# Storing a 125-row output tile as 112 rows on one DMA queue and 13 rows on another

**Profile.** One profiled execution on the slowest core, in us unless ns is written; L12 is line 12 of the kernel. 1 busy time (PEld: TensorE's weight loads), 2 busy tenths in 40 slices (PEclk: granted clock), 3 DMA queues, 4 the chain that ended last, 5 costly groups with the idle time before them and its releaser, 6 DMA issues. The chain is left out here.

```text
span 1120.7 us, 13038 instructions
## 1 busy us (share of the span) xinstructions
PE 806.3 (72%) x3455; PEld 573.4 (51%) x3456; DVE 564.6 (50%) x1326; ACT 218.0 (19%) x470; POOL 473.8 (42%) x429
## 2 busy tenths in 40 slices
PE   3534467621787777877777399798999799289994
PEld 2423356511455555554666144344666577279971
DVE  7874444413688888885364232642333237622222
ACT  3342122100122222222432000011211233111110
POOL 1677777775878777875102730403000003500000
PEclk9665555555899889899555599999999899579997
DMA  9222233234644555541741594412600304556502
GB/s 232 80 103 100 103 108 108 106 109 134 162 136 130 138 135 142 140 125 32 282 161 32 150 365 155 146 40 108 230 0 1 151 1 164 160 207 253 178 11 91
DMA packets 75777, 146.01 MB, mean 130 GB/s; under 512 B 17765, under 2 KB 43223, under 8 KB 72541
## 3 DMA queue, kind: packets, MB, share of 16 engines
q1 hardware_dynamic: 47289, 81.93, 22.6%
q0 software_dynamic: 22656, 44.21, 12.8%
q10 hardware_dynamic: 5748, 18.96, 5.0%
HBM read 94.97 MB, written 50.04 MB: 129 GB/s over the span
## 5 line engine op out<-in xcount | busy, mean ns | idle before, releaser
L185 POOL DMA_INDIRECT work<-hv_dram,we x176 | 207.6, 1180 | 62.1 <-issue 53.3
L179 POOL DMA_INDIRECT rec_dram<-we,posI x168 | 171.3, 1020 | 77.8 <-issue 41.1
L502 PE MATMUL PS<-we 128*125 128x500 bf16 x528 | 136.1, 370 | 71.7 <-DVE we L424 46.3
L502 PEld LDWEIGHTS PS<-we 128*125 128x125 bf16 x528 | 77.8, 150 | 114.8 <-DVE we L424 48.0
L506 PE MATMUL PS<-we 128*125 128x257 f32 x352 | 117.4, 418 | 25.3 <-DVE we L437 25.1
L471 PE MATMUL PS<-work 128*128 128x128 f32 x336 | 76.3, 409 | 58.7 <-DVE work L319 46.9
L471 PEld LDWEIGHTS PS<-work 128*128 128x128 f32 x336 | 71.0, 313 | 69.3 <-DVE work L319 54.0
L424 DVE TENSOR_SCALAR we<-iota_h,we 128x1250 bf16<-128x1250 f16 x176 | 93.5, 593 | 0.0
L506 PEld LDWEIGHTS PS<-we 128*125 128x125 f32 x352 | 57.8, 206 | 48.2 <-issue 33.5
L988 PE MATMUL PS<-we,sw_xbT 128*96 128x512 f32 x128 | 59.9, 613 | 0.1
L325 DVE TENSOR_TENSOR work<-PS,b2r 128x512 f32<-128x512 f32 x42 | 28.7, 684 | 60.2 <-PE PS L471 59.9
(11 more groups left out here) (365 smaller groups left out, 1364.4 us busy)
## 6 DMA issues: line engine op xcount, KB each, us to landing
we<-rec_dram SPq DMA_DIRECT2D x176, 130.0 KB, 2.1
we<-expert_w_d SPq DMA_DIRECT2D x16, 1024.0 KB, 12.3
xb<-zt SPq DMA_DIRECT2D x1, 9216.0 KB, 26.7
A<-xb SPq DMA_DIRECT2D x36, 256.0 KB, 3.2
mix_w<-w_d ACTq DMA_DIRECT2D x4, 2048.0 KB, 7.9
w1a<-w_d SPq DMA_DIRECT2D x1, 4096.0 KB, 13.5
A<-w_d SPq DMA_DIRECT2D x1, 4096.0 KB, 15.1
xb<-zt SPq DMA_DIRECT2D x1, 3072.0 KB, 10.9
```

Of the source, the lines that this page charges most:

```text
L179: pool.indirect_dma_start(out=rec_dram, out_offset=bass.IndirectOffsetOnAxis(ap=posI[:, k:k + 1], axis=0), in_=pl[:, g % 4, j, :], in_offs ...
L185: pool.indirect_dma_start(out=G[:, g % RG, j, :], out_offset=None, in_=hv_dram, in_offset=bass.IndirectOffsetOnAxis(ap=rec[:, g % RG, j, R ...
L502: pe.matmul(PS[0:TN, q3, 0:n3], oB[:, g % 4, j, 0:TN], oD[:, g % 2, j, 500 * q3:500 * q3 + n3], start=False, stop=True, skip_group_check=True)
```

**Starting point.**

| what | before |
|---|---|
| time, median of 3 runs | 1124.82 us (1118.64 to 1129.76) |
| the profiled execution: its own time | 1122.46 us |
| the profiled execution: span of its trace | 1120.7 us |
| mean granted TensorE clock | 0.795 of full speed |
| PE busy | 806.3 us (72%) |
| VectorE busy | 564.6 us (50%) |
| DMA, mean over the span | 130 GB/s |
| matmuls of the last product, L1565 | 20, from 1096.11 us, 8.82 us long |
| last addition to `X`, L1595 | starts at 1104.97 us, takes 0.69 us |

**Task.**

```python
def _L1_ffn_ref(hidden_states, gate_weight, w1, w2):
    ...
    top_vals, top_idx = jax.lax.top_k(gate_logits, TOP_K)
    routing_w = jax.nn.softmax(top_vals, axis=-1)
    ...
    y_mean = jnp.einsum('ef,edf->ed', h_mean, w2)
    y_mean = jnp.where((counts > 0)[:, None], y_mean, 0.0)
    out = jnp.einsum('tk,tkd->td', routing_w, y_mean[top_idx])
    return out.reshape(B, S, D)
...
x = x + _L0_gnn_ref(_layernorm(x, axis=-1), src, dst, ...)
x = x + _L0_ffn_ref(_layernorm(x, axis=-1)[None], ...)[0]
x = x + _L1_gnn_ref(_layernorm(x, axis=-1), edge_index, ...)
x = x + _L1_ffn_ref(_layernorm(x, axis=-1)[None], L1_ffn_gate_weight, L1_ffn_w1, L1_ffn_w2)[0]
return x
```

**Patch.** SyncE, which has nothing to do after its loads, gets the last 13 rows of each tile to store; ScalarE's stores are cut to the first 112 rows. Each queue counts its stores on a semaphore of its own, and each engine waits for its ten.

```diff
-    with Stage(nc, P, "mix", "dve2 z_ok w2_in xT ... x_ok out_ok") as st:
+    with Stage(nc, P, "mix", "dve2 z_ok w2_in xT ... x_ok out_ok end_ok") as st:
...
                         sp.dma_start(xbs[:, r, :], xb[ds((i * JU + r) * 128, 128), :]).then_inc(xin[r], 16)
+                for t in range(NT):
+                    sp.wait_ge(S["x_ok"], t + 1)
+                    sp.dma_start(out[t * TN + 112:(t + 1) * TN, :], X[112:TN, t, :]).then_inc(S["end_ok"], 16)
+                sp.wait_ge(S["end_ok"], 16 * NT)
...
                 for t in range(NT):
                     act.wait_ge(S["x_ok"], t + 1)
-                    act.dma_start(out[t * TN:(t + 1) * TN, :], X[:, t, :]).then_inc(S["out_ok"], 16)
+                    act.dma_start(out[t * TN:t * TN + 112, :], X[0:112, t, :]).then_inc(S["out_ok"], 16)
                 act.wait_ge(S["out_ok"], 16 * NT)
```

More of the change, by code:

```diff
@@ L1485, in jobs @@
 def jobs(nc, P, X, PS, w1, w1_in, spare, w2t, xb, out):
-    with Stage(nc, P, "mix", "dve2 z_ok w2_in xT xT_ok h_mm s_ok sum_mm mean_ok y_mm y_ok rT rT_ok o_mm x_ok out_ok") as st:
+    with Stage(nc, P, "mix", "dve2 z_ok w2_in xT xT_ok h_mm s_ok sum_mm mean_ok y_mm y_ok rT rT_ok o_mm x_ok out_ok end_ok") as st:
         S = st.S
```

**Predicted.** Stores on about five DMA engines bound the end. Last tile ready at 1105.7 us, plus 0.7, 0.64 and 0.85 us, ends near 1107.9 instead of 1120.7, some 12.7 us less: 1112.5 us, range 1107 to 1119.

**After the run.** Change in run time: -1.0%.

| what | before | after |
|---|---|---|
| time, median of 14 runs each | 1121.72 us (1118.53 to 1129.76) | 1112.93 us (1106.09 to 1116.91) |
| ratio after to before | | 0.9898 (95% interval 0.9877 to 0.9918) |
| profiled execution, its own time | 1122.46 us | 1116.91 us |
| profiled execution, span | 1120.7 us | 1115.2 us |
| end of the last addition to `X` | 1105.66 us | 1111.13 us |

What follows compares the result with a forecast made beforehand.

Steps and rivals of the forecast that it cites:

- The stores bound the end, on five engines: At the kernel's end, stores move at a flat 128 GB/s on about five of 16 engines while compute engines idle.
- 112 rows go to 16 engines, seven each, and 13 rows to 13, one each: In each tile's store, an engine then carries at most eight rows, 16 KB.
- The late issues, up to 1.97 us, are a full queue: Store issues before the change, the last at 1108.3 us, were read as held up by a full queue; shortest 0.27 us.
- An engine moves 25.6 GB/s, so 16 KB of a tile take 0.64 us and no backlog forms: Store transfer per tile: 0.64 us at 128 / 5 GB/s an engine, against additions every 0.86 us.
- A tail of 2.2 us: 0.7 us to the first bytes, 0.64 us of transfer, 0.85 us behind the last byte: After the last addition at 1105.7 us, the span ends near 1107.9 instead of 1120.7 us.
- 1112.5 us in all: Forecast time of the whole changed kernel, range 1107 to 1119 us; faster by over 1% was given 0.6.
- If the 13 rows fell to one engine, the gain would shrink below 1%: Small store pieces: 40 KB per tile on one engine, 1.6 us, 1119.7 us in all; within 1% given 0.38.
- an engine would run at half its rate for serving two queues: Added to all 13 rows on one engine: 3.1 us a tile, about 1135 us; slower given 0.02.

**Why the prediction was right, and where one term of it was too small.**

The measured gain, a ratio of 0.9898 (0.9877 to 0.9918), comes from the number of DMA engines that a store is spread over. A store of 125 rows ran on five of 16 engines, at 128 GB/s, and left 15.0 us of transfer and completion behind the last addition; as 112 and 13 rows it runs on 16 and 13 engines, at 270 GB/s, and leaves 4.1 us. This time, from the end of the last addition to the end of the trace, is called the tail below.

- *The stores bound the end, on five engines.* Right. When whole 125-row stores were spread over both queues, nothing was gained (1122.29 us, ratio 1.0007, interval 0.9985 to 1.0028), at the same DMA share of 0.33. When both pieces were put on one queue, the gain stayed (1111.99 us, ratio 0.9918, interval 0.9889 to 0.9947). So the row counts made it, and the second queue was not needed.
- *112 rows go to 16 engines, seven each, and 13 rows to 13, one each.* Right, by the packets: 128 and 26 a store, rows and one closing packet per engine. The shares bear this reading out: 0.33 with five closing packets a store (5/16 is 0.31), 0.07 with one (1/16 is 0.06), and 0.99 in the half microsecond that lies in a load of 128 rows of the kernel before, which made 144 packets, 16 of them under 512 B (its DMA view, 1065 to 1067 us). How many rows an engine took stands in no view. In the kernel before the five closing packets of a store, under 512 B each, come together: five start from 1105.70 to 1106.00 us, none in the next 1.70 us, five from 1107.70 to 1108.00. An even 25 rows each would look so; that 112 rows were seven each is concluded in the same way, while 13 rows over 13 engines leave one each. Moving the cut by a single row, to 113 and 12, put the large piece on one engine at 26 GB/s and took 1191.81 us. In all five sizes of store the number of engines was the largest one up to 16 that divides the rows: five for 125 rows, 16 for 112, 13 for 13, 12 for 12 and one for 113.
- *The late issues, up to 1.97 us, are a full queue.* The runs fit this, though no view shows how full a queue is: with the pieces spread none takes over 0.38 us, with whole stores at the old rate but only five on a queue none takes over 0.54 us, and with 113-row stores on one engine some took 11.5 us.
- *An engine moves 25.6 GB/s, so 16 KB of a tile take 0.64 us and no backlog forms.* At most eight rows, 16 KB, an engine fits the packets; the rate and with it the rest of this step failed. With all 16 engines writing, the mean rate was 270 GB/s, so a tile of 256 kB takes 0.95 us, more than the 0.86 us between additions. An engine was slower while it was busy (at a share of 0.85, 270 GB/s are 19.9 GB/s for each busy engine, where the same reading gave 24.2 with five), and it was not busy all the time. The additions hand over 298 GB/s and 270 leave, so the time from issue to landing grew from 2.4 to 3.6 us. The kernel before held a warning: a load that kept all 16 engines busy ran at 360 GB/s, 22.5 GB/s each and not 25.6. With the 13-row pieces left out, and a tenth of the bytes with them, landings stayed at 2.8 us and the tail was 3.1 us.
- *A tail of 2.2 us: 0.7 us to the first bytes, 0.64 us of transfer, 0.85 us behind the last byte.* It is 4.1 us. The growth of the landings is 1.2 us of the difference. The rest was there without a backlog: the first store, with none ahead of it, already took 2.4 us to land. With 0.1 us from the last addition to its issue and 0.4 us from the last landing to the end this makes 2.9 us, an estimate from the trace. The tail's gain was forecast as 12.7 us (the terms as given make 12.8) and is 11.0.
- *1112.5 us in all.* The measured median is 1112.93 us, but so close a hit is luck. Two errors met: the gain in the tail was 1.7 us smaller than summed, and the kernel before, 1124.82 us in its first three runs, came to 1121.72 us over 14. With both put right the sum gives 1110.7 us, and the 14 runs after spread from 1106.09 to 1116.91 us.
- *If the 13 rows fell to one engine, the gain would shrink below 1%.* It did not come so, as their 26 packets a store show, but a store can fall to one engine: 113 rows, a prime number, did. That an engine would run at half its rate for serving two queues was a supposition, and no run shows it: both pieces moved at 270 GB/s from two queues and at 258 GB/s from one.

Why an engine is slower when all 16 write, 19.9 against 24.2 GB/s, stays open. With only the 112-row stores it was the same (255 GB/s at a share of 0.81, 19.7 GB/s each), so the small pieces are not what slows an engine; nothing else was tried. The slowing is uneven: of the 1250 packets that carry rows in each of the two traces, 96% took at most 86 ns before and 80% after, while those of 150 ns or more rose from 2% to 12%.

**What to carry to other kernels.**

When a DMA's share sits at a flat fraction of the 16 engines, count packets per transfer: those beyond the rows were the engines used, in all five sizes here. A store whose rows ran on few engines, like the 125 here on five, is worth trying as a multiple of 16 rows and a small rest: as 112 and 13 rows it ran on 16 and 13, and the tail fell from 15.0 to 4.1 us. The cut must be exact, since one row more cost 79 us here. Look for it where the transfer is what ends last, as these stores do behind the last addition. The sum should be made with the rate that all engines reached together, 270 GB/s here, not with that of five, 128 GB/s, times 16 over five, which would be 410.

**What the runs showed of the hardware that was not expected.**

- An engine, while busy, moved 2 KB rows to memory at 24.2 GB/s while five of 16 wrote (128 GB/s at 0.33) and at 19.9 GB/s while all wrote (270 GB/s at 0.85).
- Ten whole stores on two queues ended a little worse than on one, in one trace of each: the tail was 17.1 instead of 15.0 us, at 117 instead of 124 GB/s over 19 us, with no difference in the measured times.
- ScalarE took 0.78 us for the two issues of a tile on one queue (0.36 and 0.42 us, medians); within the 0.86 us of a tile that cost the end nothing measurable.
